# Joining the maxima of two key halves on VectorE before TensorE spreads them

**Profiler page.** The page is one execution under the profiler, slowest core; times in us unless marked ns, Lnnn a source line. Parts: engine busy times, 40 slices in busy tenths (PEclk is TensorE's granted clock), DMA queues, the critical chain, the costliest instruction groups (busy, mean ns, idle before and its releaser), DMA issues.

```text
span 427.5 us, 23112 instructions
## 1 busy us (share of the span) xinstructions
PE 396.9 (93%) x9950; PEld 324.2 (76%) x9950; DVE 342.7 (80%) x701; ACT 278.5 (65%) x524; POOL 315.8 (74%) x384
## 2 busy tenths in 40 slices
PE   0899999597999999999999999999999999999985
PEld 0355555476888888887888888888888888888865
DVE  5988967575777788887888888888888888888786
ACT  2798898254667677766667667766676777666620
POOL 8668768338585778876887788888877878787560
PEclk9999999998999999999999999999999999999999
DMA  7556744934312444422552444452345244351696
GB/s 140 152 158 183 129 95 118 218 79 115 67 39 65 54 109 89 95 69 64 94 101 60 96 91 68 99 94 55 63 111 82 66 84 106 66 114 43 131 230 187
DMA packets 156272, 43.59 MB, mean 102 GB/s; under 512 B 119011, under 2 KB 152331, under 8 KB 156043
## 3 DMA queue, kind: packets, MB, share of 16 engines
q1 hardware_dynamic: 144946, 39.50, 44.0%
q10 hardware_dynamic: 11224, 2.62, 2.9%
HBM read 22.68 MB, written 16.30 MB: 91 GB/s over the span
## 4 chain that ended last, share of the span: by engine, by line
PE 61%; POOL 7%; issue 5%; SPq 5%; ACT 2%; DVE 1%; DMA 1%; POOLq 0%; ACTq 0%; DVEq 0%
PE ps_s L1242 11%; PE ps_s L1113 11%; PE ps_s L1108 11%; PE ps_o L1137 7%; PE ps_r L1173 6%; PE ps_o L1141 5%; PE ps_t L1120 3%; POOL big L968 3%; SPq L236 3%; PE ps_r L1168 3%; PE ps_t L1123 2%; POOL by_q_room L310 2%; ACT big L1291 2%; PE ps_s L1219 1%; SPq L218 1%
## 5 line engine op out<-in xcount | busy, mean ns | idle before, releaser
L968 POOL TENSOR_TENSOR big<-room,big 128x512 f16<-128x512 f32 x128 | 148.6, 1161 | 64.7 <-ACT big L1303 61.3
L1330 DVE TRANSPOSE_TENSOR_REDUCE tops<-ps_s 128x16 bf16<-128x512 f32 x256 | 169.5, 697 | 22.7 <-PE ps_s L1113 18.6
L1291 ACT ACTIVATE room<-ps_s 128x512 f32<-128x512 f32 x128 | 76.4, 597 | 102.5 <-PE ps_s L1242 100.9
L1108 PE MATMUL ps_s<-qbd,kst 96*128 96x128 f16 x1024 | 99.7, 220 | 5.2 <-PEq L337 3.1
L1113 PE MATMUL ps_s<-by_q_room,e 96*128 96x64 f16 x2048 | 103.2, 193 | 0.0
L310 POOL COPY by_q_room<-qrel 96x256 uint32<-96x256 uint32 x128 | 81.3, 652 | 16.8 <-DMA qrel<-qr_dram 11.6
L1113 PEld LDWEIGHTS ps_s<-by_q_room,e 96*128 96x128 f16 x2048 | 85.6, 97 | 0.0
L1303 ACT ACTIVATE big<-room 128x512 f16<-128x512 f32 x128 | 80.6, 629 | 3.1 <-DMA y_dram<-big 3.1
L1291 ACT ACTIVATE big<-ps_s 128x512 f32<-128x512 f32 x128 | 76.0, 594 | 7.8 <-PE ps_r L1173 7.8
L1242 PE MATMUL ps_s<-negid,mcol 128*128 128x128 bf16 x1024 | 78.4, 219 | 0.8 <-DVE mcol L1371 0.8
L1108 PEld LDWEIGHTS ps_s<-qbd,kst 96*128 96x128 f16 x1024 | 61.2, 98 | 7.5 <-issue 4.2
(11 more groups left out here) (144 smaller groups left out, 534.5 us busy)
## 6 DMA issues: line engine op xcount, KB each, us to landing
rel_dram<-xr SPq DMA_DIRECT2D x30, 256.0 KB, 3.2
xr<-rel_dram SPq DMA_DIRECT2D x60, 128.0 KB, 3.5
kst<-big SPq DMA_DIRECT2D x48, 64.0 KB, 2.0
qrel<-qr_dram SPq DMA_DIRECT2D x192, 16.0 KB
qbd<-q_dram SPq DMA_DIRECT2D x192, 16.0 KB
y_dram<-big SPq DMA_DIRECT2D x4, 512.0 KB, 3.5
gv<-relv_dram SPq DMA_DIRECT2D x8, 256.0 KB, 2.9
big<-y_dram SPq DMA_DIRECT2D x4, 512.0 KB, 5.8
```

The source lines that it names most:

```text
L968: nc.gpsimd.tensor_tensor(probs0[:, k // 8, 1, k % 8, :], p32[:, k % 2, :], probs0[:, k // 8, 0, k % 8, :], ALU.subtract).then_inc(lo0_rea ...
L1108: nc.tensor.matmul(bank[:, P * g:P * g + P], kst[:, g, S * k + P * kh:S * k + P * kh + P], rhs, start=(g == 0), stop=False, skip_group_che ...
L1291: return nc.scalar.activation(dst.rearrange("p (g q h) -> p g q h", g=G, h=HH), ps_s[:, k % 2, kh, :].rearrange("p (g h q) -> p g q h", g= ...
L1330: ins = nc.vector.tensor_reduce(tops[:, k % 2, kh, :], ps_s[:, k % 2, kh, :].rearrange("p (j c) -> p j c", c=32), X_AXIS, ALU.max, apply_t ...
```

**Timings so far.**

| | before |
|---|---|
| time, median of 3 | 431.1 us |
| profiled execution, time / span | 429.4 / 427.5 us |
| granted TensorE clock, mean | 0.994 |
| busy over the span: TensorE / VectorE / ScalarE / GpSimd | 396.9 / 342.7 / 278.5 / 315.8 us |
| busy between 52 and 400 us: TensorE / VectorE / GpSimd | 336.7 / 279.5 / 266.0 us |
| L968, GpSimd low part | x128, 148.6 us, mean 1161 ns |
| L310, GpSimd copy | x128, 81.3 us, mean 652 ns |
| L1330, maximum of one half on VectorE | x256, 169.5 us, mean 697 ns |
| share of TensorE in the chain of waits that ended last | 61% |

**Computes.**

```python
content = jnp.einsum('bhqd,bhkd->bhqk', q, k)
relative = jnp.einsum('bhqd,qkd->bhqk', q, rpk)
scores = (content + relative) / jnp.sqrt(jnp.float32(hd))
w = jax.nn.softmax(scores, axis=-1)
out = jnp.einsum('bhqk,bhkd->bhqd', w, v) + jnp.einsum('bhqk,qkd->bhqd', w, rpv)
...
x = x + attention(xn) + feed_forward(xn)     # xn = layernorm(x)
```

**Modification.** The fence and the fields of `ps_m` no longer hold the two key halves side by side: 64 fields in place of 128. After the maxima of both halves VectorE takes their elementwise maximum (128 x 16, bf16) from `tops` into a new tile `peaks`, behind a wait on its own last maximum. TensorE's four selections read 16 columns of `peaks` in place of 32 of `tops`, and the reduction to `mcol` reads 64 fields in place of 128.

```diff
-        fence = sb("fence", [P, COLS // 32, KH, 4], BF16)
+        fence = sb("fence", [P, COLS // 32, 4], BF16)
         tops = sb("tops", [P, 2, KH, COLS // 32], BF16)
+        peaks = sb("peaks", [P, 2, COLS // 32], BF16)
...
-    FIELDS = COLS // 32 * KH * 4
+    FIELDS = COLS // 32 * 4
...
-                nc.tensor.matmul(ps_m, identb[:, :], fence[:, :, :, :].rearrange("p j k a -> p (j k a)"),
+                nc.tensor.matmul(ps_m, identb[:, :], fence[:, :, :].rearrange("p j a -> p (j a)"),
                                  start=True, stop=False, skip_group_check=True)
                 for a in range(4):
-                    ins = nc.tensor.matmul(ps_m.rearrange("p (j k a) -> p k j a", k=KH, a=4)[:, :, :, a], route[:, a, :],
-                                           tops[:, k % 2, :, :], start=False, stop=(a == 3), skip_group_check=True)
+                    ins = nc.tensor.matmul(ps_m.rearrange("p (j a) -> p j a", a=4)[:, :, a], route[:, a, :],
+                                           v["peaks"][:, k % 2, :], start=False, stop=(a == 3), skip_group_check=True)
...
-                ins.then_inc(tops_ready, 1)
+                ins.then_inc(halves_ready, 1)
+                dve.wait_ge(halves_ready, n + 1)
+                nc.vector.tensor_tensor(v["peaks"][:, k % 2, :], tops[:, k % 2, 0, :], tops[:, k % 2, 1, :], ALU.max).then_inc(tops_ready, 1)
...
-                    nc.vector.tensor_reduce(mcol[:, k % 2, :], ps_m.rearrange("p (g n) -> p g n", n=8 * WAYS), X_AXIS, ALU.max).then_inc(mcol_ready, 1)
+                    nc.vector.tensor_reduce(mcol[:, k % 2, :], ps_m.rearrange("p (g n) -> p g n", n=4 * WAYS), X_AXIS, ALU.max).then_inc(mcol_ready, 1)
```

More of the change, by code:

```diff
@@ L580, in _ @@
             inverse_deviation(0)
-            nc.gpsimd.memset(v["fence"][:, :, :, :].rearrange("p j k a -> p (j k a)"), FAR).then_inc(fence_ready, 1)
+            nc.gpsimd.memset(v["fence"][:, :, :].rearrange("p j a -> p (j a)"), FAR).then_inc(fence_ready, 1)
             pool.wait_ge(fence_ready, 1)
             for r in range(4):
-                own = v["fence"][32 * r:32 * r + 32, :, :, :].rearrange("p (g w) k a -> p w g (k a)", w=WAYS)
+                own = v["fence"][32 * r:32 * r + 32, :, :].rearrange("p (g w) a -> p w g a", w=WAYS)
                 nc.gpsimd.memset(own[:, r % WAYS, :, :], 0.0).then_inc(fence_ready, 1)
@@ L898, in build_main @@
         half_ready, scores_ready = sem("half_ready"), sem("scores_ready")
-        tops_ready, routed = sem("tops_ready"), sem("routed")
+        halves_ready, tops_ready, routed = sem("halves_ready"), sem("tops_ready"), sem("routed")
         mcol_ready = sem("mcol_ready")
```

**After the run.** New time over old: 1.0335, so slower.

The changed kernel takes 444.6 us (median of 6 runs, 442.95 to 447.25) against 431.3 us for the kernel before in the same session: ratio 1.0335, 95% interval 1.0291 to 1.0378. It is slower by 3.3%, inside the stated range and 7 us under the forecast.

What follows compares the result with a forecast made beforehand. The prediction took TensorE to set the pace of the 128 units, with VectorE close behind. Join waits adding 26 us, less 4 us saved by the halved fence, led to a forecast of 452 us, range 434 to 474.

Steps and rivals of the forecast that it cites:

- The halved fence saves 4 us, the narrower selections nothing.: On TensorE: 64 fewer fence columns save at most 0.035 us, 4 us over 128 units; 16-column selections counted as nothing.
- The reduction to `mcol` shortens by 0.07 us, with nobody waiting.: The reduction to `mcol` loses some 0.07 us of its 0.29, and no engine waits for it.
- An undisturbed join takes 0.17 us and fits into the 0.33 us between the maxima and the fence.: VectorE's new maximum, undisturbed, takes 0.17 us and fits the 0.33 us between maxima and next fence, signal included.
- Beside its own time 0.16 us of slack are left.: Between maxima and fence, 0.16 us remain beside the join's own time to absorb waiting.
- The join is held until GpSimd's running operation ends.: VectorE's operation with two SBUF inputs waits for GpSimd's running operation, as one of 1.14 us in the opening did.
- A mean wait of 0.33 us at random moments, an excess of 0.2 us per unit beside the slack, 26 us in all.: Join against GpSimd's low parts (43% of loop) and copies (a quarter): 0.33 us wait, about 0.2 us excess, 26 us.
- Waits vary between nothing and 1.1 us.: The join's waits for GpSimd in the loop range from nothing to 1.1 us, making the excess exceed the plain difference.
- Where the hold sits.: The join, with its wait for GpSimd, lies on the path from VectorE's maxima to TensorE's fence.

**Why the prediction came out, step by step.**

The main cause: the join reads two operands from SBUF, and when GpSimd is at work on SBUF operands, it is held until a GpSimd operation ends, mostly the one under way. That hold lies on the path from the maxima to TensorE. With that join the kernel takes 444.6 us; with the same maximum written as a reduction of one operand 428.3 us, with one of the two inputs in PSUM 428.2 us. So the holds cost 16 us. The rest of the change gains 1.6 or 3.2 us, by the ratios of those two kernels to the one before: 0.9962 (interval 0.9920 to 1.0005, not clear of nothing) and 0.9925 (0.9878 to 0.9972).

- *The halved fence saves 4 us, the narrower selections nothing.* Right in size. The even unit fell from 2.48 to 2.44 us in every kernel without holds, 5 us over 128 units, and the kernel without any join took 425.4 us where the one before took 429.7 (ratio 0.9874, 0.9799 to 0.9949). The selections do give a part: by the medians the first one starts 0.039 us after the fence in place of 0.066, and the four follow each other every 0.025 us in place of 0.029.
- *The reduction to `mcol` shortens by 0.07 us, with nobody waiting.* Right: 289 to 218 ns on average.
- *An undisturbed join takes 0.17 us and fits into the 0.33 us between the maxima and the fence.* Right: the shortest took 0.166 us, and with the one-input join of 0.19 us the even units stayed at 2.44 us.
- *Beside its own time 0.16 us of slack are left.* Wrong: 0.06 us. By the medians the join starts 0.03 us after the maxima end, and a fence that waits for it starts 0.06 us after its end; of the 0.33 us the prediction took off the join's own time alone. So joins of 0.35 us lengthened their unit by 0.12 us.
- *The join is held until GpSimd's running operation ends.* Right in kind. The opening of the kernel before had shown it on a small operation that took 1.14 us in place of 0.16. In the loop 109 of 128 joins took over 0.18 us, and each of these ended 0.02 to 0.03 us after a GpSimd operation.
- *A mean wait of 0.33 us at random moments, an excess of 0.2 us per unit beside the slack, 26 us in all.* This is the term that was mis-sized: the holds cost 0.13 us per unit (16.3 us over 128). The join's own time was counted beside the wait, but a held join ends 0.02 to 0.03 us after GpSimd's operation, so 0.14 of its 0.166 us pass during the wait. That error and the slack that was too large nearly cancel. What made the excess smaller is that the moments weren't random. When the join started, a GpSimd operation was under way in 113 of 128 cases, more than the 68% of the loop that low parts and copies were counted to fill, but with only 0.27 us left on average over all joins, and seldom much more: 79 of the 109 held joins were held 0.08 to 0.22 us. The same meeting came back every eight units. The 0.94 us left in one unit of the kernel before was no typical one: over its 128 units the mean was 0.36 us, and three had over 0.8. With GpSimd's low part put ahead of its copies, the meeting was another and one join in eight was held 0.9 us.
- *Waits vary between nothing and 1.1 us.* Wrong. Two joins took 3.04 and 3.00 us, held through four GpSimd operations, where I had taken one as the most, and a third took 1.47 us. TensorE idled 2.7 us at each of the two, and behind one of them its clock was at 1.2 GHz for 6.8 us, in which two units took 4.34 and 3.25 us. These make 8.3 us of the 15.3 us by which the profiled loop is longer than with the one-input join: 5.25 + 5.20 + 4.34 + 3.25 less four units of 2.44. The remaining 7 us are what the other holds cost (9 us without the first nine units, where the kernel with the one-input join happened to be slower); 26 were forecast.
- *Where the hold sits.* The prediction put it on the path, and that is what matters: the same held join added to the kernel before, unused and beside TensorE's path, was held as long in sum (27.9 us) and cost 3.2 us. The longest, 2.31 us, did reach TensorE over the reduction to `mcol`, and its unit took 1.6 us more than an even one.

So the kind of cost was seen ahead, and its size was in part luck. The rise was forecast as 21 us (its terms add up to 22) and measured as 13. The short waits were taken some three times too dear, and that excess stood for the long ones that the forecast did not have.

Open: why a waiting join is let in after one GpSimd operation in most cases and passed over in a few. In the changed kernel the three joins that were under way when a copy was directly followed by a low part were all passed over; with the unused join in the kernel before one of two was. The traces show how these five meetings came about: each time GpSimd had first waited 1.8 to 3.1 us for the DMA that brings the relative queries, and then worked off copies and low parts without a gap. Turning GpSimd's order round took the holds of 3 us away, but the time moved only from 444.6 to 441.7 us, in separate sessions, which is within the noise. No run changed what GpSimd reads, or had it only write.

**What to carry to other kernels.**

Before putting a small VectorE operation on the critical path, count its SBUF inputs and look at what GpSimd does at that moment; here a free 0.17 us became 3 us twice. The same result often has a form with one SBUF input (two tiles side by side reduced over the pair, or one operand in PSUM), and here that form alone turned a loss of 3.3% into ratios of 0.9962 and 0.9925. Count the slack from the end of the last input to the start of the reader, with the two handovers in it. When two engines run from the same events, don't average their collision over random moments: line up the recurring unit, and look for its worst one.

**What the runs showed of the hardware that was not expected.**

- A VectorE operation with two SBUF inputs can be passed over repeatedly: held 3.04 us from 199.54, and 3.00 us from 243.25, through copy, low part, copy, low part, and ended 0.02 to 0.03 us behind the fourth. In the changed kernel's other cases but one (1.47 us, from 96.83) it got in behind the GpSimd operation under way, also where the next followed directly.
- Two nearly equal idle times of TensorE, 2.74 and 2.70 us, had different sequels: through and behind the first the granted clock stayed at 2.4 GHz; in the second it fell 0.6 us before TensorE's work resumed and was at 1.2 GHz for 6.8 us.
- A maximum over pairs of 16 as a reduction took 187 ns, as a tensor-tensor operation from SBUF and PSUM 171 ns, from two SBUF operands 166 ns when not held: the form costs 0.02 us at most.
